# Attention stages of a small decoder: three jobs in flight, keys and queries projected in compact form, value parts side by side

## The chip, the cores and the metric

One Trainium2 chip, one NeuronCore of it. The metric is the time of one launch on the device, in microseconds, as the median of several runs. TensorE is called PE, VectorE DVE, ScalarE ACT, GpSimd POOL and SyncE SP, as in the profile.

## The reference, cut to what matters

Two decoder layers on x (8 batches x 128 tokens x 128 channels) and a context of 8 x 77 x 128. The change touches only the first two of the six sublayers:

```python
x = _layernorm(x + _L0_attn_ref(x, Wq, Wk, Wv))             # 16 heads of 8 channels, keys = 128 tokens
x = _layernorm(x + _L0_xattn_ref(x, ctx, ctx, Wq, bq, ...))  # 16 heads, keys = 77 context rows, biases, Wo
# each head: softmax(q k^T * scale) v
# then, untouched: top-2 mixture of 8 experts; a windowed top-32 attention; plain attention on ctx;
# a quantised feed-forward
```

## The kernel before, in words

Each engine has its own program, written out by hand, and the engines meet only in semaphores. Nothing reorders the instructions: what stands first on an engine runs first.

The attention works on pairs of batches (u = 0..3, p = 0 and 1 within the pair). Its 16 heads lie in 4 groups (g) of 4 (j). In a tile qT or kT a head has 32 partitions: the bf16 high part of its 8 channels, the low part, the high part again, and at row 24 (MAXROW) the row maximum, so that one bf16 matmul over 32 rows yields products of float32 quality and subtracts the maximum. The weights wq, wk, wq2, wk2 are stored with these 32 columns per head (512 columns), so one operand of one batch is four float32 matmuls of 128 columns (`project`). ACT then writes a bf16 copy with only some rows kept (`keep_high`), and DVE (self) or POOL (cross) subtracts it from the projection, which leaves high and low parts in their rows (`split_self`, L498).

After that, for each batch: `max_scores` (PE, four banks, one for each j), `row_maxes` (DVE, four reductions), `turn_maxes` (PE), `lower_queries` (DVE), `exp_scores` (PE), `exps_of` (ACT, four exponentials of 128x512, float32), then the low part of the probabilities: `low_probs` on POOL for j = 0 and 1, `split_probs` on DVE for j = 2 and 3. `weigh` (PE) multiplies high and low probabilities with high and low values, four matmuls of 9 columns for each head. A reciprocal, a product, a residual sum and a layernorm (its power on POOL) end the job.

`attention_round(s, c)` interleaves one self job s (a pair) and one cross job c. `rounds` issues: self of pair 0 alone; three times self of pair t+1 with cross of pair t, in a hardware loop; cross of pair 3 alone. Inputs of each pair are fetched by SP when their tile comes free. x2 is copied by POOL into x2_all; the router and the rest of the kernel begin behind that.

## Time and profile before

| | |
|---|---|
| median of 3 runs | 461.77 us (457.49 to 461.92) |
| the profiled execution | 457.7 us, its span on the core 455.9 us |
| PE / DVE / ACT / POOL busy | 291.5 / 320.1 / 168.7 / 185.9 us |
| first matmul | 10.51 us |
| end of the last cross layernorm | 178.9 us |

The profile is of one execution. Busy time is a sum over stages with different limits; only the stretch from 10.5 to 178.9 us is attention, and what follows is left as it is by the change.

### The profile page before, as it was taken

How to read it: one execution, taken by the hardware profiler on the slowest of the kernel's cores; microseconds unless marked ns; L12 is line 12 of the kernel's file. 1: busy time of each engine (PE TensorE's matmuls, PEld its weight loads, DVE VectorE, ACT ScalarE, POOL GpSimd, SP SyncE). 2: the span in 40 equal slices, each digit the busy share in tenths (PEclk: the TensorE clock that was granted, in tenths of full speed). 3: DMA queues.
4: the chain of work that ended last, by engine and by line, in shares of the span. 5: the costliest groups of instructions: out<-in, count | busy, mean ns of one | idle time of the engine just before them, and what ended most of it. 6: DMA issues, size and time to landing. Idle time of an engine off the chain costs nothing.

```text
span 455.9 us, 10401 instructions
## 1 busy us (share of the span) xinstructions
PE 291.5 (64%) x3613; PEld 235.3 (52%) x3613; DVE 320.1 (70%) x1383; ACT 168.7 (37%) x316; POOL 185.9 (41%) x256
## 2 busy tenths in 40 slices
PE   0579599779868658269950576377866786575322
PEld 0458378559646546149850254356754575464001
DVE  0678777886886573875006546999999999636685
ACT  0334352253443331023320257356655564122341
POOL 5041372364344541077750414556655555101001
PEclk9958656755955755569995658666777665565555
DMA  7700000100010000024612000000000000000001
GB/s 282 241 14 12 20 4 13 30 12 12 0 30 0 23 1 24 1 57 143 185 61 93 0 1 3 1 2 2 1 0 0 0 0 1 0 1 0 1 0 46
DMA packets 13616, 15.01 MB, mean 33 GB/s; under 512 B 3663, under 2 KB 10425, under 8 KB 13459
## 3 DMA queue, kind: packets, MB, share of 16 engines
q1 hardware_dynamic: 12563, 12.75, 8.9%
q0 software_dynamic: 1024, 1.89, 1.4%
q8 instruction: 16, 0.26, 0.2%
q14 instruction: 13, 0.11, 0.1%
HBM read 11.18 MB, written 3.67 MB: 33 GB/s over the span
## 4 chain that ended last, share of the span: by engine, by line
DVE 39%; PE 30%; issue 13%; POOL 8%; ACT 4%; DMA 3%; SPq 1%; DVEq 1%; POOLq 0%; ACTq 0%
DVE hT L1757 11%; DVE best L1755 9%; PE bank L680 6%; POOL parts_all L490 5%; PE bank L893 4%; DVE self_max L1394 3%; PE bank L906 3%; PE bank L842 2%; PE bank L938 2%; DMA wa<-pack_a 1%; PE bank L763 1%; PE bank L762 1%; DVE h_max L1865 1%; DVE x_all L1684 1%; PE bank L748 1%
## 5 line engine op out<-in xcount | busy, mean ns | idle before, releaser
L1757 DVE MATCH_REPLACE8 hT<-best,hT 128x96 f32<-128x96 f32 x192 | 44.0, 241 | 0.0
L490 POOL TENSOR_TENSOR parts_all<-probs_odd 128x512 bf16<-128x512 f32 (+1 forms) x16 | 20.0, 1269 | 44.6 <-ACT probs_odd L1146 44.6
L1001 PE MATMUL bank<-wa,kept 128*96 128x128 f32 x64 | 13.5, 380 | 34.3 <-DVE kept L1767 34.3
L1755 DVE MAX8 best<-hT 128x8 f32<-128x96 f32 x192 | 32.9, 243 | 0.0
L680 PE MATMUL bank<-xT_in,wa 128*128 128x128 f32 x128 | 24.1, 374 | 10.5 <-DMA wa<-pack_a 10.5
L1146 ACT ACTIVATE probs_odd<-bank 128x512 f32<-128x512 f32 (+1 forms) x32 | 16.4, 596 | 34.2 <-PE bank L734 34.2
L1001 PEld LDWEIGHTS bank<-wa,kept 128*96 128x96 f32 x64 | 10.1, 173 | 36.5 <-DVE kept L1767 36.2
L538 POOL TENSOR_TENSOR rstd<-var,neg_half 128x4 f32<-128x4 f32 x8 | 8.2, 1031 | 50.5 <-DVE var L1678 50.5
L680 PEld LDWEIGHTS bank<-xT_in,wa 128*128 128x128 f32 x128 | 23.4, 287 | 10.5 <-issue 10.5
L1010 PEld LDWEIGHTS bank<-vw,hid 96*32 96x32 f32 x512 | 23.4, 155 | 8.6 <-ACT hid L1266 8.6
L1010 PE MATMUL bank<-vw,hid 96*32 96x17 f32 x512 | 24.3, 216 | 5.6 <-ACT hid L1266 5.6
L524 POOL DMA_INDIRECT uT<-xb_dram,pair x16 | 17.8, 1110 | 18.2 <-issue 17.6
L1409 DVE TENSOR_TENSOR parts_all<-probs_all 128x512 bf16<-128x512 f32 (+1 forms) x16 | 21.2, 1366 | 5.5 <-ACT probs_all L1146 5.5
L490 POOL TENSOR_TENSOR parts_all<-probs_all 128x512 bf16<-128x512 f32 (+1 forms) x16 | 22.2, 1408 | 6.2 <-ACT probs_all L1146 6.2
L1266 ACT ACTIVATE hid<-bank 96x512 f32<-96x512 f32 x16 | 9.3, 592 | 33.9 <-PE bank L1001 33.9
L587 POOL TENSOR_TENSOR parts_all<-best,probs_all 128x768 f32<-128x768 f32 x8 | 11.9, 1486 | 23.1 <-DVE best L1755 23.1
L1394 DVE TENSOR_REDUCE self_max<-bank 128x4 bf16<-128x512 f32 x32 | 19.9, 688 | 0.6 <-PE bank L708 0.6
L498 POOL TENSOR_TENSOR cross_qT<-q_full,cross_q_high 128x512 bf16<-128x512 f32 x8 | 9.1, 1157 | 25.8 <-ACT cross_q_high L1127 25.7
L1409 DVE TENSOR_TENSOR parts_all<-probs_odd 128x512 bf16<-128x512 f32 (+1 forms) x16 | 14.7, 960 | 6.6 <-ACT probs_odd L1146 6.6
L530 POOL DMA_INDIRECT y_dram<-k_all,pair x16 | 15.8, 987 | 7.2 <-issue 4.6
L893 PE MATMUL bank<-xbT,w_in 128*128 128x256 f32 x64 | 17.5, 421 | 1.9 <-ACT xbT L1198 0.9
L1666 DVE COPY k_all<-bank 128x256 f32<-128x256 f32 x8 | 3.4, 424 | 21.2 <-PE bank L906 21.2
(324 smaller groups left out, 1032.6 us busy)
## 6 DMA issues: line engine op xcount, KB each, us to landing
w_in<-w SPq DMA_DIRECT2D x16, 256.0 KB, 2.8
wb<-pack_b SPq DMA_DIRECT2D x1, 1405.5 KB, 9.2
y_dram<-x3T_all SPq DMA_DIRECT2D x2, 512.0 KB, 6.5
xb_dram<-x_all SPq DMA_DIRECT2D x16, 64.0 KB, 1.6
got_all<-y_dram SPq DMA_DIRECT2D x2, 512.0 KB, 4.3
wa<-pack_a SPq DMA_DIRECT2D x1, 776.0 KB, 6.2
wa<-pack_a SPq DMA_DIRECT2D x1, 641.5 KB, 4.5
xT_in<-x_cols SPq DMA_DIRECT2D x8, 64.0 KB, 1.9
```

Source lines behind the costliest of these rows:

```text
L490: g.tensor_tensor(p_low[at][j][0:K], probs[at][j][0:K], p_high[at][j][0:K], ALU.subtract).then_inc(S("probs01_ready"), 1)
L524: g.indirect_dma_start(out=xb_all[:, e, h, :], out_offset=None, in_=xb_dram, in_offset=bass.IndirectOffsetOnAxis(ap=pair[:, e, h:h + 1], a ...
L530: g.indirect_dma_start(out=y_dram, out_offset=bass.IndirectOffsetOnAxis(ap=pair[:, e, h:h + 1], axis=0), in_=yb_all[:, e, h, :], in_offset ...
L680: last = mm(bank[dst_bank][:, gi * width:(gi + 1) * width], w[:, gi * P:(gi + 1) * P], src[:], start=True, stop=True)
L893: last = mm(bank[2 + 2 * p + c // 2][:, (c % 2) * CAP:(c % 2 + 1) * CAP], w1_in[p][:, c * P:(c + 1) * P], xbT[p][:], start=True, stop=True)
L1001: last = pe.transpose(bank[3 + h][0:SEEN, i * P:(i + 1) * P], kept[p][:, 4 * h + i, :], ident)
L1010: last = mm(bank[5][32 * q:32 * q + 32, h * (HE + 1):(h + 1) * (HE + 1)], keptT[:, q // 2 * 4 + gi * 2 + q % 2, 32 * j:32 * j + 32], vw[p] ...
L1146: sc.activation((probs_all, probs_odd)[at][0:K, j * G * T:(j + 1) * G * T], bank[j][0:K, :], ACT.Exp, scale=SCALE[share.a]).then_inc(S("ex ...
L1394: v.tensor_reduce(maxes[a][p][:, :, 32 * j + MAXROW], bank[j][:, 0:G * K].rearrange("q (g k) -> q g k", g=G), AX.X, ALU.max).then_inc(S("m ...
L1409: v.tensor_tensor(p_low[at][j][0:K], probs[at][j][0:K], p_high[at][j][0:K], ALU.subtract).then_inc(S("probs23_ready"), 1)
L1755: step = v.max(best[p][:, r, i, :], src[:, i, :])
L1757: step = v.match_replace(work[p][:, i, :], best[p][:, r, i, :], src[:, i, :], TAKEN)
```

## The change

**Jobs.** A job is one kind of attention on one pair. The eight jobs run in the order self 0, self 1, self 2, cross 0, self 3, cross 1, cross 2, cross 3. A stage holds up to four of them in different phases, without a loop: w is projected, y has its row maxima found, x is exponentiated and weighed, z is finished (cross: output projection; both: layernorm). A job moves on by one phase with each stage, so there are 11 stages, numbered 0 to 10 in what follows; stages 2 to 7 have a w, a y and an x. q, k and v tiles exist three times. `max_scores` uses banks 0 and 1 in turn, `exp_scores` banks 2 and 3, projections and turned maxima banks 4 and 5 (WORK), weighing and output projection banks 6 and 7 (SUMS).

**Projection.** The 128 real columns of each weight are copied once into a narrow tile (ACT for self, DVE for cross). For a pair one float32 matmul of 256 (or 154) columns gives q or k in compact form (`compact`); ACT takes the bf16 high part, DVE the low part (`low_parts`), both 128 x 256, the cross biases being added here; and `select` spreads them into the 32-row form by 8 matmuls with bf16 selection matrices for each of q and k of a pair. ACT copies the result to qT and kT (`keep_parts`, four copies of 128x512 for a self pair). The two rounding passes of 128x512 per operand and batch are gone (ACT `keep_high`, DVE `split_self` and `add_bias`, POOL L498).

**Values.** High and low values lie side by side (18 columns), so `weigh` has two matmuls per head in place of four, and DVE adds the two halves with a reduction (`add_parts`). The value bias of the cross attention and bo are turned into one row once (`find_output_bias`), which POOL adds to x1 (`add_output_bias`).

**Splits of probabilities.** POOL takes j = 0, 1, 2, DVE j = 3 alone.

**Loads.** All of x is loaded at the start, transposed and plain, ahead of the second part of the weights (896 KB, where 128 KB of x and 77 KB of context stood), and the context once; the loads in the loop are gone. Layernorm powers are one instruction for a pair, and x2 is written straight into x2_all.

```diff
+        qT_of = [sb(f"qT{i}", [P, G, 2, T], BF16) for i in range(3)]
+        kT_of = [sb(f"kT{i}", [P, G * 2 * T], BF16) for i in range(3)]
+        v_of = [[sb(f"v{i}{p}", [P, HEADS, 2, HD + 1], BF16) for p in (0, 1)] for i in range(3)]
+        ORDER = [("self", 0), ("self", 1), ("self", 2), ("cross", 0), ("self", 3), ("cross", 1), ("cross", 2), ("cross", 3)]
...
+            sp.dma_start(xT_all[:, 2 * T:TOK].rearrange("d (b t) -> d b t", b=B - 2), x_cols[2:B].rearrange("b d t -> d b t")
+                         ).then_inc(S("xT_more_loaded"), 16)
+            sp.dma_start(x_all[:], x_rows.rearrange("b t d -> t b d")).then_inc(S("x_loaded"), 16)
             sp.dma_start(wa[:, COLS_A["wq2"][0]:WIDTH_A], pack_a[:, COLS_A["wq2"][0]:WIDTH_A]).then_inc(S("wa2_loaded"), 16)
...
+            def select(job, what):
+                width = 2 * (T if what == "q" else job.K)
+                if what == "q":
+                    pe.wait_ge(S("low_ready"), job.i * 2 + 2)
+                for half in (0, 1):
+                    if what == "k":
+                        pe.wait_ge(S("kept_parts"), job.i * 4 + half + 1)
+                    for gi in (2 * half, 2 * half + 1):
+                        out = bank[WORK[half]][:, (gi % 2) * width:(gi % 2 + 1) * width]
+                        mm(out, sel[what][0][:, gi, :], high_of[what][:, 0:width], start=True, stop=False)
+                        last = mm(out, sel[what][1][:, gi, :], low_of[what][:, 0:width], start=False, stop=True)
+                    last.then_inc(S("selected"), 1)
...
-                        mm(out_h, p_high[at][j][0:K, gi, :], v_high[a][p][0:K, h, :], start=True, stop=False)
-                        mm(out_h, p_high[at][j][0:K, gi, :], v_low[a][p][0:K, h, :], start=False, stop=False)
-                        mm(out_h, p_low[at][j][0:K, gi, :], v_high[a][p][0:K, h, :], start=False, stop=False)
-                        last = mm(out_h, p_low[at][j][0:K, gi, :], v_low[a][p][0:K, h, :], start=False, stop=True)
+                        mm(out_h, p_high[p][j][0:K, gi, :], v_h, start=True, stop=False)
+                        last = mm(out_h, p_low[p][j][0:K, gi, :], v_h, start=False, stop=True)
```

The order on PE in a stage, all lines of it new, with the calls of one condition put on one line (ahead of `compact` PE waits for v_ready of job i-1 and qm_ready of job i-2, and a cross w has its x1 turned there by `turn_x1`):

```python
            def stage(z, x, y, w):
                if x: exp_scores(x, 0, 0)
                if y: max_scores(y, 0, 0)
                if z and z.a == "cross": turn_attention(z)
                if w:
                    compact(w, "k"); compact(w, "q")
                if x: exp_scores(x, 0, 2)
                if z and z.a == "cross": output_projection(z)
                if y: max_scores(y, 0, 2)
                if w: select(w, "q")
                if x: weigh(x, 0, 0); exp_scores(x, 1, 0)
                if y: max_scores(y, 1, 0)
                if w: select(w, "k")
                if x: weigh(x, 0, 2); exp_scores(x, 1, 2)
                if w: project_values(w, 0); project_values(w, 1)
                if y: max_scores(y, 1, 2)
                if x: weigh(x, 1, 0)
                if y: turn_maxes(y, 0, w)
                if x: weigh(x, 1, 2)
                if y: turn_maxes(y, 1, w)
```

**Where it moves instructions.** DVE, before, from the middle of a round: the last row maximum of the self job, the biases, the low values of both jobs, the first maximum of the cross job. (ISA and REGISTER_ALU rows compute what to wait for.)

```order
L1394 TENSOR_REDUCE self_max<-bank 128x4
L1380 TENSOR_TENSOR k_full<-bank,wa 128x308 x2
L1386 REGISTER_ALU
L1387 TENSOR_TENSOR self_v_low<-bank,self_v_high 128x16x8
L1386 REGISTER_ALU
L1387 TENSOR_TENSOR self_v_low<-bank,self_v_high 128x16x8
L1386 ISA
L1387 TENSOR_TENSOR cross_v_low<-bank,cross_v_high 77x16x8
L1386 REGISTER_ALU
L1387 TENSOR_TENSOR cross_v_low<-bank,cross_v_high 77x16x8
L1393 ISA
L1394 TENSOR_REDUCE cross_max<-bank 128x4
```

It holds no split of probabilities; those of the same two jobs stand together behind all their maxima.

DVE in the changed kernel, stage 6 (w = cross 2, y = cross 1, x = self 3, z = cross 0): L1389 are row maxima of y, L1378 low parts of w, L1403 splits of x, L1409 `add_parts` of x, L1430 to L1446 sum and statistics of z.

```order
L1389 TENSOR_REDUCE max<-bank 128x4 x2
L1378 SCALAR_TENSOR_TENSOR low_k<-bank,bias_k,high_k 128x154
L1378 SCALAR_TENSOR_TENSOR low_q<-bank,bias_q,high_q 128x256
L1403 TENSOR_TENSOR parts_all<-probs_all 128x512
L1430 TENSOR_TENSOR got_all<-bank,got_all 128x128 x2
L1389 TENSOR_REDUCE max<-bank 128x4 x2
L1441 BN_STATS cross_stats<-got_all 128x6 x2
L1444 BN_AGGR cross_mv<-cross_stats 128x2 x2
L1446 TENSOR_SCALAR cross_var_eps<-cross_mv 128x2
L1389 TENSOR_REDUCE max<-bank 128x4 x2
L1409 TENSOR_REDUCE head_sums<-bank 128x144
L1403 TENSOR_TENSOR parts_all<-probs_odd 128x512
```

The maxima of one job now stand in pairs, with splits, statistics and low parts of three other jobs between them.

ACT, before, in a round: all copies of both jobs stand ahead of the first exponential.

```order
L1127 ACTIVATE cross_q_high<-q_full,wa 128x512
L1136 ACTIVATE self_v_high<-bank 128x16x8 x2
L1130 ACTIVATE cross_k_high<-k_full,wa 128x308 x2
L1136 ACTIVATE cross_v_high<-bank 77x16x8 x2
L1142 ISA
L1145 ISA
L1146 ACTIVATE probs_odd<-bank 77x512
```

ACT in the changed kernel, stage 4 (w = self 3, x = self 2): L1137 are exponentials, L1105 the compact high parts, L1120 and L1122 `keep_parts`, L1127 high values.

```order
L1137 ACTIVATE probs_all<-bank 128x512 x2
L1105 ACTIVATE high_k<-bank 128x256
L1105 ACTIVATE high_q<-bank 128x256
L1137 ACTIVATE probs_all<-bank 128x512 x2
L1120 ACTIVATE qT<-bank 128x512 x2
L1137 ACTIVATE probs_odd<-bank 128x512 x2
L1122 ACTIVATE kT<-bank,is_max 128x512 x2
L1137 ACTIVATE probs_odd<-bank 128x512 x2
L1127 ACTIVATE v<-bank 128x16x8 x2
```

The second batch's exponentials now stand behind the copies of another job's q and k.

## Rows read from the trace of the kernel before

**Rows 1.** Page, part 1: busy time of each engine.

```profile
PE 291.5 (64%) x3613; PEld 235.3 (52%) x3613; DVE 320.1 (70%) x1383; ACT 168.7 (37%) x316; POOL 185.9 (41%) x256
```

**Rows 2.** Windows: each round of attention, and all behind it (us; busy per engine; PEclk; DMA; GB/s).

```profile
0.00:10.50 10.50, 0.00 (x0) 0.02 (x1) 0.27 (x1) 0.00 (x0) 5.82 (x26) 1.00 0.79 278
10.50:36.90 26.40, 18.10 (x255) 16.11 (x256) 17.12 (x35) 9.57 (x17) 6.50 (x6) 0.70 0.38 126
36.90:75.30 38.40, 31.25 (x492) 25.91 (x491) 29.86 (x69) 15.62 (x33) 16.67 (x18) 0.63 0.05 11
...
113.30:151.20 37.90, 26.84 (x470) 20.91 (x469) 29.80 (x68) 13.75 (x31) 16.86 (x19) 0.63 0.03 9
151.20:178.90 27.70, 20.43 (x260) 16.23 (x261) 15.52 (x35) 8.71 (x19) 10.57 (x12) 0.62 0.04 11
178.90:455.90 277.00, 164.08 (x1653) 130.65 (x1653) 197.64 (x1111) 105.71 (x186) 112.59 (x159) 0.65 0.09 26
```

**Rows 3.** Timeline of DVE, rounds 0, 1 and 2: start, us, line, names, count, idle before.

```profile
20.54 2.49 DVE L1394 TENSOR_REDUCE self_max<-bank 128x4 bf16<-128x512 f32 x4 [0.56 <-PE bank L708]
...
49.70 1.64 DVE L1394 TENSOR_REDUCE cross_max<-bank 128x4 bf16<-128x308 f32 x4 [0.31 <-PE bank L708]
...
110.62 0.48 DVE L1459 BATCH_NORM_STATS2 self_stats<-y_sum 128x6 f32<-128x128 f32 x2
...
111.66 0.59 DVE L1365 TENSOR_SCALAR x<-got_all,cross_mv,cross_rstd 128x128 f32<-128x128 f32 x2
```

**Rows 4.** Lines one by one, DVE, POOL and ACT: duration ns min/median/max.

```profile
L1409 DVE TENSOR_TENSOR parts_all<-probs_odd x16: 679/720/1528, 27.0 to 166.3; 128x512 bf16<-128x512 f32 x8, 77x512 bf16<-77x512 f32 x8
L1409 DVE TENSOR_TENSOR parts_all<-probs_all x16: 691/1520/1528, 29.1 to 169.2; 128x512 bf16<-128x512 f32 x8, 77x512 bf16<-77x512 f32 x8
...
L490 POOL TENSOR_TENSOR parts_all<-probs_odd x16: 1035/1262/1514, 26.1 to 165.7; 128x512 bf16<-128x512 f32 x8, 77x512 bf16<-77x512 f32 x8
...
L1402 DVE TENSOR_TENSOR self_qT<-self_qT,bank x8: 675/680/689, 24.0 to 130.7; 128x512 bf16<-128x512 bf16 x8
...
L1387 DVE TENSOR_TENSOR self_v_low<-bank,self_v_high x8: 283/284/284, 22.9 to 123.1; 128x128 bf16<-128x128 f32 x8
...
L1666 DVE COPY k_all<-bank x8: 420/424/425, 209.8 to 234.0; 128x256 f32<-128x256 f32 x8
...
L1146 ACT ACTIVATE probs_odd<-bank x32: 583/595/617, 25.4 to 165.5; 128x512 f32<-128x512 f32 x16, 77x512 f32<-77x512 f32 x16
...
L1127 ACT ACTIVATE self_q_high<-bank,wa x8: 683/687/688, 15.3 to 114.8; 128x512 bf16<-128x512 f32 x8
```

**Rows 5.** Lines one by one, PE: float32 128x256 and bf16 128x384 matmuls.

```profile
L893 PE MATMUL bank<-xbT,w_in x64: 379/379/793, 198.0 to 230.0; 128*128 128x256 f32 x64
...
L982 PE MATMUL bank<-mask_bf,ident_bf x16: 326/413/528, 274.0 to 372.9; 128*128 128x384 bf16 x16
```

**Rows 6.** Windows of PE in round 2: us, busy, granted clock, DMA, GB/s.

```profile
79.00:81.00 2.00, 2.00 (x20) 1.00 0.00 0
97.00:99.00 2.00, 1.71 (x55) 0.50 0.00 0
```

**Rows 7.** Timeline of PE: first and last of 16 weighing matmuls of one j.

```profile
95.61 0.19 PE L748 MATMUL bank<-cross_v_high,probs_odd 77*128 77x9 bf16 x1
...
96.03 0.17 PE L751 MATMUL bank<-cross_v_low,parts_all 77*128 77x9 bf16 x1
```

**Rows 8.** Timeline of DVE and POOL at the end of attention.

```profile
171.97 0.49 DVE L1426 TENSOR_TENSOR got_all<-bank,cross_rec 128x128 f32<-128x128 f32 x2
...
178.58 0.35 DVE L1365 TENSOR_SCALAR x<-got_all,cross_mv,cross_rstd 128x128 f32<-128x128 f32 x1 [0.16 <-POOL cross_rstd L482]
...
177.50 1.05 POOL L482 TENSOR_TENSOR cross_rstd<-cross_var_eps,neg_half 128x1 f32<-128x1 f32 x2 [7.37 <-DVE cross_var_eps L1472]
```

**Rows 9.** Timeline of PE at the start, and a window of all engines there.

```profile
10.51 5.62 PE L680 MATMUL bank<-xT_in,wa 128*128 128x128 f32 x32 [10.51 <-DMA wa<-pack_a]
...
8.00:10.50 2.50, 0.00 (x0) 0.02 (x1) 0.00 (x0) 0.00 (x0) 0.00 (x0) 1.00 1.01 427
```

More of the change, by code:

```diff
@@ L341, in decoder_kernel, with __init__ @@
         COLS4 = [slice(0, TOK // 2), slice(TOK // 2, TOK)]
[L343 to L360 removed]
+        class Job:
+            def __init__(self, i, a, u):
+                self.i, self.a, self.u = i, a, u
+                self.K = KEYS[a]
+                self.set = i % 3
@@ L405, in _ @@
+            sp.wait_ge(S("pool_consts"), 27)
             for h in (0, 1):
@@ L518, in _ @@
+            stages(stage)
+            pool.wait_ge(S("pool_consts"), 28)
             pool.wait_ge(S("y_zeroed"), 32)
@@ L1179, in _, with keep_high @@
-            act.wait_ge(S("wa_loaded"), 16)
-            rounds(act, attention_round)
+            def keep_high(job, what):
+                width = 2 * (T if what == "q" else job.K)
+                src = bank[WORK[0] if what == "q" else WORK[1]][:, 0:width]
+                act.wait_ge(S("compacted"), job.i * 2 + (2 if what == "q" else 1))
+                if job.a == "self":
+                    ins = sc.activation(high_of[what][:, 0:width], src, ACT.Copy)
+                else:
+                    act.wait_ge(S("bias_loaded"), 128)
+                    ins = sc.activation(high_of[what][:, 0:width], src, ACT.Identity, bias=bias_col[what][:])
+                ins.then_inc(S("high_ready"), 1)
@@ new lines, in keep_parts @@
+            def keep_parts(job, what):
+                width = 2 * (T if what == "q" else job.K)
+                to = qT_of[job.set][:] if what == "q" else job.kT_all()
+                for half in (0, 1):
+                    act.wait_ge(S("selected"), job.i * 4 + (0 if what == "q" else 2) + half + 1)
+                    dst = to[:, 2 * half:2 * half + 2].rearrange("p g b t -> p (g b t)")
+                    src = bank[WORK[half]][:, 0:2 * width]
+                    if what == "q":
+                        ins = sc.activation(dst, src, ACT.Copy)
+                    else:
+                        ins = sc.activation(dst, src, ACT.Identity, bias=is_max[:])
+                    ins.then_inc(S("kept_parts"), 1)
@@ new lines, in _ @@
+            act.wait_ge(S("wa_loaded"), 16)
+            sc.activation(is_max[:], A("k_bias"), ACT.Copy, scale=-1.0).then_inc(S("high_ready"), 1)
+            act.wait_ge(S("high_ready"), 1)
+            for what in ("k", "q"):
+                sc.activation(narrow["self"][what][:].rearrange("d (h r) -> d h r", r=HD),
+                              A(WEIGHT["self"][what]).rearrange("d (h r) -> d h r", r=32)[:, :, 0:HD], ACT.Copy
+                              ).then_inc(S("self_narrow"), 1)
+            stages(stage)
```

847 lines of the change are left out of this document (381 added, 466 removed).

## The prediction

> **What bounds the kernel now.** Start with the page's busy times [rows 1]: DVE leads with 320.1 of 455.9 us, and no engine is full. Then cut the span at the rounds of attention [rows 2]. Attention runs from 10.5 to 178.9 us: 26.4 us for self of pair 0 alone, three mixed rounds of 37.9 to 38.4 us (two jobs each, so 19 us a job), 27.7 us for the last cross job. DVE works 29.8 us of a mixed round's 38, 17.1 of the first 26.4 and 15.5 of the last 27.7. All of attention holds 122 us of DVE work in 168 us. DVE is thus the nearest to a bound, and 46 us are its waits on chains through PE, ACT and POOL, above all in the two rounds with one job. Behind 178.9 us lie 277.0 us that the change leaves alone.
>
> **DVE's work, part by part.** A row maximum of a self job follows the one before it at 0.60 us (four take 2.49), of a cross job at 0.39 [rows 3]: 4.8 and 3.15 us for the eight of a pair, as before. The roundings of q and k were four 128x512 passes of 0.68 for a self pair; they become two of 128x256 from PSUM, 0.42 each by the 128x256 copy [rows 4], 0.75 together. Low values stay (0.5). Splits fall from four to two a job. Such a split takes 0.68 us alone and 1.52 beside POOL's [rows 4]; since POOL now splits during most of a stage I take 1.45, 2.9 a job. `add_parts` is new: 288 elements a partition, by the cross maximum's 308 at 0.39, 0.4 each. One reciprocal and one product for two batches: 0.7. `lower_queries` 2 x 0.68. Residual sum and statistics 1.5 (a pair of bn_stats is 0.48 [rows 3]), layernorm 0.6, cross sum 0.55. Summed by stage (0 and 1 together, then 2 to 10): 8.7, 13.4, 13.9, 12.3, 12.4, 13.9, 10.7, 11.2, 6.7, 2.3, in all 105 us against 122.
>
> **The other engines in a full stage.** ACT: eight exponentials at 0.52 (0.60 each, overlapping), four copies of 128x512 at 0.66, two of 128x256 at about 0.42, values 0.5: 8.4 us. POOL: six splits of 1.04 alone to 1.51 us [rows 4] and a power (two take 1.05 [rows 8]): 7 to 9.7. PE's clock decides its price: in round 2 it is granted 1.00 (2.4 GHz) among the dense float32 projections and 0.50 (1.2 GHz) while scores and weighing wait for each other [rows 6]; a round's mean is 0.63 [rows 2]. The dense projections go, so I take 1.2 GHz. A selection matmul of 256 bf16 columns is then 0.21 us by one column a cycle (384 columns last 0.33 to 0.53 with the drain [rows 5]): 16 make 3.4 us. Two compact float32 matmuls at 0.38 to 0.79 [rows 5]: 0.8. Weighing: 16 matmuls pass in 0.44 us [rows 7], and a j now has 8: 1.8 a job in place of 3.5. Scores, turned maxima and values some 4: PE 10 us. So no engine but DVE comes near the stage's length, and what matters is where DVE, which takes its list in order, meets a late partner.
>
> **One stage walked through** (w, y, x, z all self; t = 0 when DVE ends `lower_queries` of y, batch 1, of the stage before; a hop between engines 0.15 us). DVE: sum and statistics to 1.5, two maxima to 2.7, layernorm of z to 3.3, low parts to 4.05 (PE had compacted w by 1.1, ACT rounded by 1.75: hidden), split of batch 0 to 5.55, two maxima to 6.75. Bank 0 is free only now: PE's next scores, as in round 0 where DVE sat 0.56 us [rows 3], let the maxima go on from 7.35 to 8.55. **First stall 0.6.** PE meanwhile selected q (4.2 to 6.05), ACT copied it (to 6.85) and took batch 1's first two exponentials (to 7.9). PE selects k behind those scores, 7.3 to 9.1, then weighs: `add_parts` can start at 9.65. **Second stall 1.1.** ACT copies k to 9.9 and only then takes the last two exponentials, to 11.1: the split of batch 1 starts there. **Third stall 1.0.** Then low values to 13.1, maxima to 14.3, `lower_queries`, `add_parts`, division, `lower_queries` to 16.7. So 13.9 busy, 2.7 to 2.8 waiting.
>
> **The other stages**, the same way. A cross y makes the maxima 1.65 cheaper, but the chain over k does not shorten as much: stage 4, 15.9. In stages 3 and 7 w is the cross job whose x1 comes out of that same stage's layernorm; its transposes, copy and compact matmuls (0.45 + 0.45 + 0.7, a second float32 pass and hops) stand ahead of DVE's low parts: plus 2.7 to 3. In stage 6 z is cross: plus 2.3 of sum and statistics, 1.0 of it inside stalls. That gives 14.9, 19.4, 15.9, 16.8, 16.6, 18.2 for stages 2 to 7, 12.5 for 8 and 9.8 for 9 (POOL's six splits). Stage 10 is the end that took 6.6 us from the division at 171.97 to the last layernorm at 178.93 [rows 8]; without the two bias matmuls and one of two powers, 5.2. Stages 0 and 1 have nothing to hide behind: one pass compact to low values 7.8, the output bias 0.6, then a job's maxima between another's selections: 19.6. Sum 148.9 us.
>
> **The start.** PE waits for the second part of the weights, landing before 10.51 us [rows 9]. Up to then 278 GB/s x 10.5 us = 2.9 MB moved [rows 2], of which 1.8 MB was issued up to and including those weights. Now 2.5 MB is. If they keep their turn they land at 9.5; if as much of the later loads slips in as before, 0.7 MB more at 427 GB/s [rows 9] makes 12.2. I take 11.5. ACT's narrow copies and DVE's selection matrices (six small copies behind POOL's clearing) fit ahead of it.
>
> **Sum.** 11.5 + 148.9 = 160.4 against 178.9: minus 18.5. POOL's copy of x2 ahead of the router goes: minus 0.5. The profiled execution took 457.7, so 438.7. It was the lower end of three runs (median 461.77, 4.1 above it); I put the forecast at 440.
>
> **A rule of the skill.** The fast and the slow split in [rows 4] are what the Trainium skill's "SBUF — State Buffer", section "Who interferes with whom", describes: a VectorE tensor_tensor with both inputs in SBUF contends with a GpSimd instruction that reads SBUF, and whoever comes first holds the read interface for the whole instruction. It speaks against this change, which keeps POOL splitting for two thirds of a stage. The rows price it: at 1.45 a split as here; were every split to cost 0.68, some 1.5 us a stage, 10 to 12 us in all, would go, and the time be about 429. So the rule is in the forecast.
>
> **Rivals.**
> *A, DVE full.* The stalls close because PE runs at 2.4 GHz. Walked again with 0.11 us a selection, a stage is 0.8 shorter (k is kept at 9.2, the split starts at 10.3): 433. If also the hops and stalls vanish, the stages 2 to 10 cost their DVE work plus 6 us of tail waits: 11.5 + 18 + 103 = 132, hence 411. For: in a mixed round DVE is busy 29.8 of 38 with two jobs, and three hide more. Against: the three stalls come from the order of the lists, and the clock shortens them by 0.8 of 2.7 alone. A page of the skill, "TensorE: Matmul & The Clock Gate", Part 1, says that the default is throttled and activity releases it; the windows agree in that 1.00 stands at the dense projections only [rows 6].
> *B, no gain:* the jobs are not in flight in effect, since each in-order queue passes the slowest job's wait on to the two others. Then a job costs what it did, 19 us, and fill and drain are as now: eight x 19 plus 16 for fill and drain is the 168 us of before: 458 to 462. For: B needs only 2 us more a stage than my walk. Against: DVE's work itself shrank by 17 us.
> *C, slower:* ACT's four copies of 128x512 for w (2.8 us at 0.69 [rows 4]) fall wholly on the path of x's exponentials in each of the eight stages, where my walk has about half of them there, and with them POOL's batch-1 splits start late: DVE would wait 3.3 us more a stage. It decides from 2.9 us more a stage on: (178.9 + 4.6 - 160.4) / 8. 8 x 3.3 = 26: 466. Against: in the walk PE, not ACT, is late at k, and ACT has 8.4 us of work in 16.7.
>
> **How the numbers follow.** Forecast (stages of 15 to 18 us, 427 to 452): 0.74. A in its full form, under 427: 0.13. B: 0.08. C: 0.05. The bounds of the unknowns are minus 2 to plus 0.7 us for the start, minus 11 for the splits, minus 7 for the clock, and plus 12 for stalls half as long again. Range 420 to 454: it leaves out the better half of A, and B and C. A measurement of this kernel, whose runs differ by 1%, tells about 1%. Faster by over 1%: 0.90; within 1%: 0.05; slower: 0.05.
>
> **What the new profile would show.** First matmul at 9.5 to 12.2 us; last cross layernorm near 160; from there 276 to 277 us to the end. Full stages of 15 to 19 us on DVE, longest those of stages 3 and 7. DVE waiting for ACT's exponentials at the batch-1 split and for PE at `add_parts`, each about 1 us; PE's granted clock 0.5 to 0.6 in attention; splits on DVE near 1.4 us, on POOL 1.3. The forecast is wrong if a full stage's DVE idle time is under 1 or over 5 us, if the stages 0 and 1 cost far from 20, or if the 277 us behind attention change.

## The result and the profile after

The changed kernel takes 445.99 us (median of 4 runs, 444.67 to 446.99), the kernel before, timed beside it on the same chip, 459.63 (4 runs, 455.73 to 461.92): a ratio of 0.973, 95% interval 0.969 to 0.977. That is 12.3 us less by the ratio; the forecast was 440. Its profiled execution took 444.67 us with a span of 442.8, where the prediction's sum said 438.7. One execution of the kernels below, the profiled one of the kernel with its gaps filled (435.10 us), is in a slower state, and no ratio uses it.

The page, part 1, beside [rows 1]:

```profile
PE 282.4 (64%) x2979; PEld 217.3 (49%) x2979; DVE 302.2 (68%) x1347; ACT 175.0 (40%) x333; POOL 179.0 (40%) x250
```

PE issues 634 matmuls fewer, yet its busy time falls by 9 us only. DVE has 18 us less.

Windows of all engines, cut at the end of each stage (when DVE ends the second `lower_queries`; stages 0 and 1 together, then 2, 3 and so on to 10, then all behind attention), beside [rows 2]:

```profile
0.00:11.90 11.90, 0.00 (x0) 0.02 (x1) 1.99 (x9) 1.99 (x4) 6.98 (x32) 1.00 0.73 214
11.90:32.44 20.54, 17.15 (x110) 10.37 (x110) 9.10 (x19) 8.22 (x19) 0.00 (x0) 0.83 0.59 202
32.44:48.59 16.15, 14.31 (x166) 10.29 (x162) 11.32 (x22) 8.97 (x18) 6.16 (x6) 0.50 0.01 1
48.59:68.56 19.97, 13.49 (x162) 10.00 (x162) 14.16 (x29) 8.14 (x18) 7.97 (x8) 0.50 0.01 2
68.56:85.23 16.67, 13.32 (x160) 10.08 (x160) 12.27 (x29) 7.99 (x17) 6.79 (x7) 0.50 0.01 2
85.23:101.89 16.66, 13.94 (x164) 10.48 (x164) 13.60 (x30) 8.12 (x19) 8.27 (x9) 0.50 0.00 1
101.89:117.81 15.92, 13.13 (x167) 10.06 (x166) 11.46 (x30) 8.32 (x20) 7.53 (x8) 0.61 0.06 18
117.81:136.75 18.94, 13.34 (x164) 10.20 (x164) 12.82 (x30) 7.93 (x19) 8.29 (x9) 0.50 0.01 2
136.75:149.23 12.48, 8.57 (x135) 6.42 (x134) 9.89 (x25) 4.70 (x12) 7.17 (x8) 0.50 0.08 22
149.23:160.17 10.94, 5.76 (x93) 4.37 (x92) 6.13 (x16) 3.69 (x9) 6.41 (x7) 0.50 0.04 11
160.17:165.10 4.93, 4.03 (x16) 3.23 (x17) 2.08 (x11) 1.09 (x3) 0.69 (x1) 0.50 0.12 34
165.10:442.80 277.70, 165.41 (x1652) 131.80 (x1652) 197.39 (x1111) 105.83 (x186) 112.73 (x158) 0.63 0.08 25
```

Attention ends at 165.1 us, where it ended at 178.9: 13.8 less. What lies behind it takes 277.7, where it took 277.0. In the full stages DVE is busy 11 to 14 of 16 to 20 us. The granted clock is 0.50 (1.2 GHz) in all of them but stage 6.

Stage 4 on DVE (w, x and z self, y cross), its main rows (start, us, line, names, count, idle before and its releaser), beside [rows 3] and the walk in the prediction:

```profile
69.80 0.86 DVE L1389 TENSOR_REDUCE max<-bank 128x4 bf16<-128x308 f32 x2
70.72 2.05 DVE L1366 TENSOR_SCALAR got_all<-y_sum,self_mv,self_rstd 128x128 f32<-128x128 f32 x2
...
73.36 0.88 DVE L1403 TENSOR_TENSOR parts_all<-probs_all 128x512 bf16<-128x512 f32 x1
...
76.62 0.87 DVE L1389 TENSOR_REDUCE max<-bank 128x4 bf16<-128x308 f32 x2 [1.61 <-PE bank L689]
78.86 0.46 DVE L1409 TENSOR_REDUCE head_sums<-bank 128x144 f32<-128x288 f32 x1 [1.37 <-PE bank L738]
80.51 1.14 DVE L1403 TENSOR_TENSOR parts_all<-probs_odd 128x512 bf16<-128x512 f32 x1 [1.19 <-ACT probs_odd L1137]
...
84.55 0.68 DVE L1397 TENSOR_TENSOR qT<-qT,bank 128x512 bf16<-128x512 bf16 x1
```

All three stalls of the walk are there, in its order: PE's scores (1.61; 0.76 in stages 2 and 3), PE's weighing ahead of `add_parts` (1.37), ACT's exponentials ahead of the batch-1 split (1.19). What the walk has not is in the second line: the two layernorm instructions of a self job take 2.05 us, not 0.6. POOL in the same stretch:

```profile
69.97 0.71 POOL L466 TENSOR_TENSOR self_rstd<-self_var_eps,neg_half 128x2 f32<-128x2 f32 x1 [4.83 <-DVE self_var_eps L1446]
70.65 3.03 POOL L472 TENSOR_TENSOR parts_all<-probs_all 128x512 bf16<-128x512 f32 x3
```

POOL ends the power that the layernorm needs at 70.68, and in the same moment starts three splits, up to 73.68. One by one (duration ns min/median/max), the layernorm of self and of cross jobs, and the splits of DVE and POOL, beside [rows 4]:

```profile
L1366 DVE TENSOR_SCALAR got_all<-y_sum,self_mv,self_rstd x8: 750/1064/1077, 51.0 to 120.9; 128x128 f32<-128x128 f32 x8
L1366 DVE TENSOR_SCALAR x_all<-got_all,cross_mv,cross_rstd x8: 327/332/346, 114.8 to 164.8; 128x128 f32<-128x128 f32 x8
L1403 DVE TENSOR_TENSOR parts_all<-probs_all x8: 858/1143/1333, 36.4 to 151.1; 128x512 bf16<-128x512 f32 x4, 77x512 bf16<-77x512 f32 x4
...
L472 POOL TENSOR_TENSOR parts_all<-probs_all x24: 1034/1038/1047, 33.0 to 150.9; 128x512 bf16<-128x512 f32 x12, 77x512 bf16<-77x512 f32 x12
```

The same instruction takes 0.33 us where POOL has no split beside it and 1.06 where it has. At the start, the first matmul, beside [rows 9]:

```profile
11.91 1.19 PE L658 MATMUL bank<-x_all,w_self_k 128*128 128x256 f32 x2 [11.91 <-DMA wa<-pack_a]
```

### The profile page after: what moved, and what is told of

It reads as the page before. It is cut to its first block, busy times and chain, and to the rows that moved or that the text cites. A ratio compares the mean times of both kernels' runs of the same rounds, so it can differ in the third digit from the quotient of the medians.

```text
span 442.8 us, 8741 instructions
## 1 busy us (share of the span) xinstructions
PE 282.4 (64%) x2979; PEld 217.3 (49%) x2979; DVE 302.2 (68%) x1347; ACT 175.0 (40%) x333; POOL 179.0 (40%) x250
## 4 chain that ended last, share of the span: by engine, by line
DVE 47%; PE 32%; issue 8%; ACT 6%; DMA 4%; POOL 2%; SPq 0%; DVEq 0%; POOLq 0%; ACTq 0%
DVE hT L1710 12%; DVE best L1708 9%; PE bank L881 4%; PE bank L894 3%; DVE max L1389 3%; PE bank L670 3%; DVE parts_all L1403 3%; PE bank L714 3%; PE bank L658 2%; PE bank L671 2%; DMA wa<-pack_a 2%; PE bank L830 2%; PE bank L926 2%; DVE got_all L1366 2%; DVE qT L1397 2%
## 5 line engine op out<-in xcount | busy, mean ns | idle before, releaser
L472 POOL TENSOR_TENSOR parts_all<-probs_all 128x512 bf16<-128x512 f32 (+1 forms) x24 | 24.4, 1038 | 44.3 <-ACT probs_all L1137 44.3
L1389 DVE TENSOR_REDUCE max<-bank 128x4 bf16<-128x512 f32 (+1 forms) x64 | 34.4, 580 | 8.1 <-PE bank L689 7.9
L472 POOL TENSOR_TENSOR parts_all<-probs_odd 128x512 bf16<-128x512 f32 (+1 forms) x24 | 24.9, 1056 | 18.3 <-ACT probs_odd L1137 18.2
L1137 ACT ACTIVATE probs_all<-bank 128x512 f32<-128x512 f32 (+1 forms) x32 | 17.3, 591 | 29.8 <-PE bank L714 29.5
L989 PEld LDWEIGHTS bank<-wa,kept 128*96 128x96 f32 x64 | 10.2, 175 | 36.7 <-DVE kept L1720 36.4
L1137 ACT ACTIVATE probs_odd<-bank 128x512 f32<-128x512 f32 (+1 forms) x32 | 17.3, 591 | 11.8 <-PE bank L714 11.8
L568 POOL TENSOR_TENSOR parts_all<-best,probs_all 128x768 f32<-128x768 f32 x8 | 11.9, 1485 | 22.5 <-DVE best L1708 22.5
L714 PE MATMUL bank<-qT,kT 32*128 32x128 bf16 (+1 forms) x256 | 19.6, 301 | 2.1 <-ACT probs_odd L1137 1.0
L881 PE MATMUL bank<-xbT,w_in 128*128 128x256 f32 x64 | 18.7, 444 | 1.9 <-ACT xbT L1198 0.9
L511 POOL DMA_INDIRECT y_dram<-k_all,pair x16 | 15.8, 985 | 8.2 <-DVE k_all L1619 4.6
L738 PE MATMUL bank<-v,parts_all 128*128 128x18 bf16 (+1 forms) x256 | 17.9, 175 | 0.0
L689 PE MATMUL bank<-kT,qT 32*128 32x128 bf16 (+1 forms) x256 | 17.1, 274 | 0.7 <-DVE max L1389 0.7
L1203 ACT ACTIVATE hT<-bank 128x512 f32<-128x512 f32 x16 | 9.6, 597 | 19.7 <-PE bank L881 19.7
```

The source lines that it names most:

```text
L472: g.tensor_tensor(p_low[p][j][0:job.K], probs[p][j][0:job.K], p_high[p][j][0:job.K], ALU.subtract).then_inc(S("probs012_ready"), 1)
L689: last = mm(bank[j % 2][:, gi * job.K:(gi + 1) * job.K], job.qT(p)[rows, gi, :], job.kT(p)[rows, gi, :], start=True, stop=True)
L714: last = mm(bank[2 + j % 2][0:job.K, gi * T:(gi + 1) * T], job.kT(p)[rows, gi, :], job.qT(p)[rows, gi, :], start=True, stop=True)
L738: last = mm(out_h, p_low[p][j][0:K, gi, :], v_h, start=False, stop=True)
L881: last = mm(bank[2 + 2 * p + c // 2][:, (c % 2) * CAP:(c % 2 + 1) * CAP], w1_in[p][:, c * P:(c + 1) * P], xbT[p][:], start=True, stop=True)
L989: last = pe.transpose(bank[3 + h][0:SEEN, i * P:(i + 1) * P], kept[p][:, 4 * h + i, :], ident)
```

## The experiments

Twelve kernels ran in three groups, each group on one chip beside seven runs of the kernel before (medians 457.52, 458.96 and 458.71 us). All ratios are to those; the changed kernel's is 0.973. Where a difference from the changed kernel is given in us, it is the difference of the ratios times 459. Beside it stands the length of stages 3 to 8 in the profiled execution, from the start of the second `lower_queries` of stage 2 to that of stage 8. It leaves out stages 0 and 1, which differed by 2 us between executions of the same code there, and the part behind attention, which took 275.2 to 279.3 us in kernels that don't touch it. The lengths also hold what the granted clock did: in the changed kernel it rose to 1.00 once in stages 2 to 8, in stage 6, and in other kernels elsewhere or not at all.

| kernel | ratio | us from changed | stages 3 to 8, us |
|---|---|---|---|
| changed | 0.973 | | 100.6 |
| POOL held back | 0.960 | -6.0 | 96.1 |
| four weighings | 0.982 | +4.1 | 106.0 |
| order on PE and ACT | 0.963 | -4.7 | 98.9 |
| splits 2:2 | 0.966 | -3.4 | 98.9 |
| start | 0.966 | -3.2 | 100.7 |
| selection twice | 0.980 | +3.0 | 106.1 |
| POOL, order and start | 0.942 | -14.4 | 94.3 |
| the same, splits 2:2 | 0.946 | -12.8 | 96.8 |
| the same, gaps filled | 0.936 | -17.0 | 91.5 |
| the same, both | 0.941 | -15.1 | 94.2 |

**Jobs in flight.** Is the number of jobs the cause of the gain, or only the smaller work? One job alone:

```diff
-            known = [None] * 3 + JOBS + [None] * 3
-            for i in range(len(JOBS) + 3):
-                stage(*known[i:i + 4])
+            for job in JOBS:
+                stage(None, None, None, job)
+                stage(None, None, job, None)
+                stage(None, job, None, None)
+                stage(job, None, None, None)
```

> The changed kernel with one job in flight: each job passes its four phases before the next begins. Same instructions. Theory 'depth' (the gain comes from jobs hiding each other's chains): a self job needs about 8 us for projection, 10 for maxima, 12 for exponentials and weighing, 4 for the end; eight jobs about 270 us in place of 153, so some 560 us in all. Theory 'smaller work' (the compact forms and halved weighing bring most of the gain): well under 500 us.

Measured 511.95 us, ratio 1.119 (1.115 to 1.124). Two jobs, the compact projection of the next beside the weighing of the one before, and the maxima of the next beside the residual sum of the one before:

```diff
+            before = None
+            for job in JOBS + [None]:
+                stage(None, before, None, job)
+                stage(before, None, job, None)
+                before = job
```

> The changed kernel with two jobs in flight (projection of one beside exponentials of the other, then maxima of the one beside the end of the other); same instructions, one more wait of PE for lowered queries. Theory 'depth': about 23 us a job, 480 to 490 us, slower than the kernel before, although each job's work is smaller. Theory 'smaller work': between the two kernels, 446 to 460 us.

Measured 476.35 us, ratio 1.042 (1.037 to 1.047). From the `lower_queries` of one self job to that of the next DVE takes 27.7 us (28.61 to 56.30) with one in flight and 23.0 (28.59 to 51.59) with two; the stages 3 to 7 of the changed kernel are 17.6 each on average. The mixed rounds of before took 19 us a job [rows 2]. The smaller work alone, with one or two jobs in flight, is therefore slower than before; by the ratios the changed kernel is 32 us faster than with two jobs. Depth was priced too high in the expectations all the same, above all for one job (512 measured, some 560 expected). These are two schedules out of many: the smaller work in the interleaving of the kernel before, which has two jobs in flight too, was not run.

**POOL held back during the self layernorm.** One wait, for POOL to start its splits after the two layernorm instructions:

```diff
                 if z and z.a == "self":
                     power(z)
+                    pool.wait_ge(S("x1_ready"), z.n(1))
                 if x:
                     low_probs(x, 0)
```

> The changed kernel; POOL, ahead of its first split of a stage, waits until DVE has applied the layernorm of the self job z. Theory 'held up' (that layernorm takes 1.8 to 2.0 us for two instructions only because POOL's split holds an SBUF port they share): each of the four pairs falls to 0.6 us, and as they lie on DVE's path the time falls by 4 to 5.5 us, to 441 (ratio to before 0.962). Rival 'given back': DVE waits next for ACT's rounded keys or queries anyway, and the time stays within 1 us. Rival 'inherent': the pair keeps 1.8 us.

Measured 438.89 us (436.63 to 442.40), ratio 0.960 (0.955 to 0.965): 6.0 us under the changed kernel, with no work taken away. The first theory expected 441. Its layernorm line by line, and stage 4 of it:

```profile
L1367 DVE TENSOR_SCALAR got_all<-y_sum,self_mv,self_rstd x8: 336/340/346, 53.0 to 119.1; 128x128 f32<-128x128 f32 x8
```

```profile
71.54 0.60 DVE L1367 TENSOR_SCALAR got_all<-y_sum,self_mv,self_rstd 128x128 f32<-128x128 f32 x2
...
73.20 0.69 DVE L1404 TENSOR_TENSOR parts_all<-probs_all 128x512 bf16<-128x512 f32 x1 [0.40 <-ACT probs_all L1138]
```

The pair is back at 0.60 us. The split behind it runs in 0.69 instead of 0.88, but DVE now waits 0.40 for its exponentials. Stages 3 to 8 are 4.5 us shorter in all.

**The value parts apart again.** Four weighing matmuls of 9 columns a head in place of two of 18:

```diff
-                        mm(out_h, p_high[p][j][0:K, gi, :], v_h, start=True, stop=False)
-                        last = mm(out_h, p_low[p][j][0:K, gi, :], v_h, start=False, stop=True)
+                        for half in (0, 1):
+                            for part in (0, 1):
+                                last = mm(out_h[:, half * (HD + 1):(half + 1) * (HD + 1)],
+                                          (p_high, p_low)[part][p][j][0:K, gi, :],
+                                          job.v(p)[0:K, h, half, :], start=(part == 0), stop=(part == 1))
```

> The changed kernel with four weighing matmuls of 9 columns per head again, in place of two of 18; all else equal, the sum over the two halves too. 0.44 us more of PE for each j, 3.5 a job. Theory 'on the path' (add_parts waits for PE in each stage): 0.9 to 1.3 us a stage, plus 7 to 10 us in all, 453 to 456. Rival 'hidden' (PE has slack in a stage of 16 us with 13 busy): within 2 us of 446.

Measured 448.62 us, ratio 0.982 (0.979 to 0.986): 4 us slower than the changed kernel. The work added is 14 us and not the 28 that the expectation's 3.5 a job come to: a j gets 8 matmuls more, half of the 16 that pass in 0.44 us [rows 7], and the weighing keeps PE busy for 33.5 us where it was 19.9. The time lies between the two expectations. Stages 3 to 8 are 5.4 us longer. In stage 4 DVE's waits on PE grow by 0.42 each:

```profile
78.05 0.87 DVE L1391 TENSOR_REDUCE max<-bank 128x4 bf16<-128x308 f32 x2 [2.03 <-PE bank L689]
80.71 0.46 DVE L1411 TENSOR_REDUCE head_sums<-bank 128x144 f32<-128x288 f32 x1 [1.79 <-PE bank L739]
```

Of a job's four weighing calls one stands ahead of each of those two waits; the two others pass beside DVE's own work.

**The order on PE and ACT.** Scores for the third maxima pair ahead of weighing, and the last exponentials ahead of the key copies:

```diff
                 if w:
                     select(w, "q")
                 if x:
-                    weigh(x, 0, 0)
                     exp_scores(x, 1, 0)
                 if y:
                     max_scores(y, 1, 0)
-                if w:
-                    select(w, "k")
                 if x:
-                    weigh(x, 0, 2)
+                    weigh(x, 0, 0)
                     exp_scores(x, 1, 2)
+                if w:
+                    select(w, "k")
+                if x:
+                    weigh(x, 0, 2)
...
-                if w:
-                    keep_parts(w, "k")
                 if x:
                     exps_of(x, 1, 2)
+                if w:
+                    keep_parts(w, "k")
```

> The changed kernel, with TensorE scoring the maxima of batch 1 (first pair) ahead of the weighing, the last score pair for the exponentials ahead of the key selection, and ScalarE taking the last two exponentials ahead of the copies of the selected keys. In the changed kernel VectorE stands 0.8 us at the third maxima pair and 1.19 us at the batch-1 split in each full stage, both for these pieces. If those waits are on the path and nothing else is late, 8 stages give up to 1.2 to 1.6 us each: 434 to 437. If the keys and value parts, now later on ScalarE, become the next wait, 1 us a stage comes back at the value parts: 443 to 446.

Measured 440.68 us, ratio 0.963 (0.958 to 0.968): 4.7 us under the changed kernel, between the two expectations. Stage 4:

```profile
75.45 0.87 DVE L1390 TENSOR_REDUCE max<-bank 128x4 bf16<-128x308 f32 x2 [1.20 <-PE bank L689]
79.20 0.46 DVE L1410 TENSOR_REDUCE head_sums<-bank 128x144 f32<-128x288 f32 x1 [2.88 <-PE bank L738]
79.58 0.68 DVE L1404 TENSOR_TENSOR parts_all<-probs_odd 128x512 bf16<-128x512 f32 x1
```

The wait at the split is gone, 0.41 of the one at the maxima too, and the split runs in 0.68 beside an idle POOL. But `add_parts`, which stands in front of the split, now waits 2.88 us in place of 1.37: 1.51 of the 1.60 taken away comes back one instruction earlier, and what the stage gains is mostly the shorter split. Stages 3 to 8 are 1.8 us shorter. The rival was right that a wait would take its place, and wrong on the place. Of the rest of the timed 4.7 us the profiled execution shows 2.3 behind attention (275.4 in place of 277.7), where nothing was changed, so 4.7 is more than this edit can be shown to bring.

**Splits shared 2:2.** GpSimd takes pieces 0 and 1, VectorE 2 and 3:

```diff
-                for j in (0, 1, 2):
+                for j in (0, 1):
                     pool.wait_ge(S("exp_ready"), job.before(p) * 4 + (j + 1))
...
-                dve.wait_ge(S("exp_ready"), job.before(p) * 4 + J)
-                v.tensor_tensor(p_low[p][3][0:job.K], probs[p][3][0:job.K], p_high[p][3][0:job.K], ALU.subtract
-                                ).then_inc(S("probs3_ready"), 1)
+                for j in (2, 3):
+                    dve.wait_ge(S("exp_ready"), job.before(p) * 4 + j + 1)
+                    v.tensor_tensor(p_low[p][j][0:job.K], probs[p][j][0:job.K], p_high[p][j][0:job.K], ALU.subtract
+                                    ).then_inc(S("probs3_ready"), 1)
```

> The changed kernel with the splits shared 2:2 again: GpSimd takes pieces 0 and 1 of each batch, VectorE pieces 2 and 3. One split more of 1.14 us on VectorE for each of 16 batches is 18 us more of its work. Theory 'the moved split is on VectorE's path': 455 to 464, so that this part alone is worth more than the whole change. Rival 'it fills stalls': VectorE waits 0.97 and 1.19 us a stage for pieces of weighing, which GpSimd's third split delays, and these would shrink: 446 to 452. With fewer splits on GpSimd the self layernorm pair may also fall from 1.8-2.05 to 0.6 us.

Measured 442.93 us (441.52 to 444.71), ratio 0.966 (0.962 to 0.970): not 10 to 18 us slower, but 3.4 us faster. Both expectations fell. Stage 4:

```profile
74.11 1.27 DVE L1404 TENSOR_TENSOR parts_all<-probs_all 128x512 bf16<-128x512 f32 x2
...
77.38 0.87 DVE L1389 TENSOR_REDUCE max<-bank 128x4 bf16<-128x308 f32 x2 [1.21 <-PE bank L689]
79.21 0.46 DVE L1410 TENSOR_REDUCE head_sums<-bank 128x144 f32<-128x288 f32 x1 [0.96 <-PE bank L738]
80.17 1.29 DVE L1404 TENSOR_TENSOR parts_all<-probs_odd 128x512 bf16<-128x512 f32 x2 [0.49 <-ACT probs_odd L1137]
```

Two splits take 1.29 us when POOL has ended its two, where one beside POOL's third takes 1.14, so DVE pays 0.15 us for a whole split more. Each of the three waits is 0.4 to 0.7 shorter, but not because POOL has less to do: in the changed kernel its third piece of batch 0 is done at 73.68, and PE begins to weigh with it at 78.20 only. Stage 5 shows where the gain comes from, as the granted clock is 0.50 in it in both kernels. The changed kernel, whose stage 5 begins at 85.23:

```profile
93.50 1.29 DVE L1389 TENSOR_REDUCE max<-bank 128x4 bf16<-128x512 f32 x2 [1.41 <-PE bank L689]
...
96.74 1.14 DVE L1403 TENSOR_TENSOR parts_all<-probs_odd 77x512 bf16<-77x512 f32 x1 [1.22 <-ACT probs_odd L1137]
```

The splits shared 2:2, stage 5 beginning at 85.03:

```profile
93.30 1.29 DVE L1389 TENSOR_REDUCE max<-bank 128x4 bf16<-128x512 f32 x2 [0.99 <-PE bank L689]
...
96.05 1.36 DVE L1404 TENSOR_TENSOR parts_all<-probs_odd 77x512 bf16<-77x512 f32 x2 [0.74 <-ACT probs_odd L1137]
```

The third maxima pair starts 8.27 us into the stage in both: PE's scores come when they came, and DVE, which has one split more behind it, waits less for them. What moves is the split of batch 1, which starts 11.02 us into the stage in place of 11.51. DVE's first piece is now piece 2, for which one of ACT's last two exponentials is enough, so the added work lies in what was a wait, and the stage is 0.27 shorter. In stage 4 the granted clock rose to 1.00 from 78.3 to 81.7 us besides, as it did not in the changed kernel, and half of the key selections pass at 0.11 us in place of 0.21; how much of that stage's 0.95 us is the split's is not shown. Stages 3 to 8 are 1.8 us shorter. Giving POOL the third piece gains nothing here. The self layernorm pair stays at 2.05, for POOL still begins beside it.

**Selection twice.** Each pair of selection matmuls is issued a second time into the same place (`for again in (0, 1):` around the two).

> The changed kernel with every selection matmul issued twice into the same place, with the same result. That is 8 more matmuls an operand at 0.21 us (256 columns) or 0.12 us (154): 1.7 us for each of 12 operands of 256 columns and 1.0 for each of 4 of 154, 24.6 us more of TensorE's work in the attention. Theory 'TensorE's selection is on the path, because VectorE's third maxima pair, the sums and the batch-1 split all wait for pieces behind it': most of it, 460 to 470. Rival 'VectorE's work is the bound and TensorE's is hidden': 446 to 452.

Measured 450.30 us (447.69 to 452.53), ratio 0.980 (0.974 to 0.986): 3.0 us slower than the changed kernel, and 5.4 more in stages 3 to 8 of the profiled execution. The time is within the rival's range, but 24.6 us is not what was added. The selections keep PE busy for 39.7 us here and for 27.3 in the changed kernel, 12.4 more, because the added work sped PE up. Stage 5, windows of PE (us, busy, clock, DMA share, GB/s), and first and last of the sixteen key selections:

```profile
94.00:98.00 4.00, 3.41 (x17) 0.50 0.02 4
98.00:99.00 1.00, 1.00 (x31) 0.65 0.00 0
99.00:101.00 2.00, 2.00 (x50) 1.00 0.00 0
```

```profile
99.17 0.24 PE L671 MATMUL bank<-high_k,sel_k 128*128 128x154 bf16 x1
...
100.18 0.23 PE L672 MATMUL bank<-low_k,sel_k 128*128 128x154 bf16 x1
```

PE had worked without a pause since 94.6 when the granted clock rose to 1.00 (2.4 GHz). Sixteen key selections then passed in 1.08 us, where the eight of the changed kernel need 1.0 at 0.125 each.

In stages 3 to 7 the selections take 24.7 us in place of 16.2. Of these 8.5 us 5.4 came through in the stages' length: stages 4 to 7 grew by 1.1 to 1.95 us each, and stages 3 and 8 (whose w is empty) not at all. So about two thirds of what is added to PE's selections is on the path. That they are hidden, as the rival has it, isn't shown; the time stays low mostly because less was added than was counted.

**The start.** The remaining tokens and the token rows are issued behind the second half of the first pack (two `dma_start` calls moved down one place).

> The changed kernel with the remaining transposed tokens and the token rows issued behind the second half of the first weight pack, which the start waits for (first matmul at 11.91 us on that transfer). If the pack lands earlier by the time the two transfers share the engines, 1 to 1.5 us: 444.5 to 445, and the first matmul at 10.5 to 10.9. If it is issue time or latency that sets it, no change; a wait for the tokens in the second stage would cost up to 1 us.

Measured 443.16 us (438.25 to 443.54), ratio 0.966 (0.964 to 0.969): 3.2 us under the changed kernel, twice what was expected. The pack now lands so early that the first matmul, at 8.8 us, waits for DVE's last selection matrix:

```profile
8.78 1.19 PE L658 MATMUL bank<-x_all,w_self_k 128*128 128x256 f32 x2 [8.78 <-DVE sel_k L1496]
```

11.91 less 8.78 is 3.1, about the timed gain; stages 3 to 8 keep their length. In this execution, the shortest of the five (438.25 us), stages 0 to 2 took 2.9 us less too (33.8 for 36.7), with the granted clock recorded at 1.00 for 17 us of them where it was for 7. Whether the moved transfers have a part in that is open.

**Together:** the wait of POOL, the order and the start.

> The changed kernel with three edits together: GpSimd waits for the self layernorm before its splits, the order of e1_order on TensorE and ScalarE, and the start order of e3_start. If the gains add: 438.9 for the first alone, less 6 to 10 for the order and 1 to 1.5 for the start, 428 to 432. If the waits give the gain back to each other, as at the batch-0 split where the first edit alone already showed 0.4 us, 434 to 438.

Measured 432.48 us (431.25 to 435.14), ratio 0.942 (0.938 to 0.946): 14.4 us under the changed kernel, where 6.0, 4.7 and 3.2 make 13.9. They add, in stages 3 to 8 too: 6.3 us, where 4.5 and 1.8 make 6.3. On top of it the 2:2 split:

> The kernel of the three edits together with the splits shared 2:2. Two splits of VectorE that run beside none of GpSimd's took 1.29 us together, one beside GpSimd's 1.14, so VectorE pays 0.15 us a batch more and GpSimd's last piece comes 1.0 us sooner. If what held for the changed kernel (442.9 against 446.0) holds here: 429 to 433. If the new order on TensorE has made GpSimd's third split harmless: 433 to 436.

Measured 432.44, ratio 0.946 (0.940 to 0.951): no difference in the time, and 2.5 us more in stages 3 to 8. In the new order DVE doesn't wait for ACT at the split of batch 1, so the second piece has no wait to fill; and POOL, held back for the layernorm, now splits batch 0 beside DVE, whose two pieces take 2.54 us in stage 4. The gap of stages 3 and 7, where w is the cross job that needs the x1 of the same stage, filled with pieces of x and y on all three engines:

```diff
                 if y:
                     row_maxes(y, 0, 0)
                 if z and z.a == "self":
                     layernorm_apply(z)
+                early = w is not None and w.i in (3, 7)
+                if early:
+                    row_maxes(y, 0, 2)
+                    split_probs(x, 0)
                 if w:
                     low_parts(w, "k")
```

> The kernel of the three edits together, and in the two stages in which the cross queries need the token rows that the same stage normalizes (the fourth and the eighth), maxima, exponentials and the batch-0 split of the other two jobs are taken ahead of the projection on all three engines. VectorE stood 1.78, 0.95 and 0.66 us there, 3.4 us a stage. If the pieces fill it: 5 to 6 us less, 426 to 428. If the pieces' own inputs come late, or the selection behind them ends the stage later: 430 to 434.

Measured 430.53 us (427.31 to 435.10), ratio 0.936 (0.931 to 0.942): the fastest kernel here, 6.4% under before and 3.8% under the changed one, though its lead on the three edits, 2.6 us by the ratios, is inside the intervals. It is in the range of the second expectation: the gap closes, and DVE's next wait grows. The stages show the effect: stage 3 takes 16.6 us and stage 7 15.8, where they took 18.4 and 17.4 without the edit; stages 4, 5 and 8, which the edit doesn't touch, keep 15.0, 15.7 and 12.5. In stage 3 the gap ahead of the low parts is gone and 3.22 us stand at `add_parts`:

```profile
49.93 0.59 DVE L1380 TENSOR_SCALAR got_all<-y_sum,self_mv,self_rstd 128x128 f32<-128x128 f32 x2
50.79 1.30 DVE L1403 TENSOR_REDUCE max<-bank 128x4 bf16<-128x512 f32 x2 [0.26 <-PE bank L690]
51.99 1.20 DVE L1417 TENSOR_TENSOR parts_all<-probs_all 128x512 bf16<-128x512 f32 x1
53.11 0.36 DVE L1392 SCALAR_TENSOR_TENSOR low_k<-bank,bias_k,high_k 128x154 bf16<-128x154 f32 x1
...
58.67 0.46 DVE L1423 TENSOR_REDUCE head_sums<-bank 128x144 f32<-128x288 f32 x1 [3.22 <-PE bank L739]
```

With both:

> Both together. If each brings what it should: 423 to 428. If they fill the same stalls: as the better of the two alone.

Measured 432.93, ratio 0.941 (0.934 to 0.947): no better, and its stages 3 to 8 are again 2.6 us longer than with the 3:1 split. The gap edit alone takes 2.8 us out of them.

## Why the prediction was right, and where it missed

**Mechanism.** The gain is all in attention and, as forecast, needs the third job in flight, in the schedules that were run. The lengths of stages 2 to 10 answer the prediction's list with 16.15, 19.97, 16.67, 16.66, 15.92, 18.94, 12.48, 10.94 and 4.93: 132.7 us for 129.3, none off by more than 1.3. Stages 3 and 7 are the longest, stage 3 with 19.97 above the 15 to 19 us of the list of signs. Stages 0 and 1 took 20.5 for 19.6, the start 11.9 for 11.5. Together attention ends 4.7 us later than forecast, and the part behind it took 277.7 in place of 276.5: 6.0 us in all.

**The term that was mis-sized: "layernorm 0.6" of a self job.** It is 1.8 to 2.05 a pair. The four pairs come to 5 us more than forecast, and the one wait that removes the contention gives back 4.5 in stages 3 to 8 and 6.0 in the time: 438.9, near the forecast. The walk took that price from [rows 3], where the pair ran beside a power of POOL, and no split. It had priced POOL's neighbourhood into the splits and nowhere else, and the layernorm is the one instruction that POOL itself sets off.

**An error the other way, "1.45 a split".** DVE's splits took 1.14 at the median; sixteen held 18.3 us, not 23.2. POOL's took 1.04 and not 1.3. So DVE's sum in the stages came out at 102.8 us, near the 105.5 of the list, though two of its terms were off by 5 us each, in opposite directions: that is luck. Stage by stage the list is up to 2.4 us off. It has 12.4 for stage 5, whose y is self, 13.9 for stage 6, whose y is cross, and 10.7 for stage 7; DVE was busy for 13.60, 11.46 and 12.82.

**Stalls.** Named rightly and in order: 0.6, 1.1 and 1.0 forecast; 0.62 to 1.61 (none in stage 6), 0.26 to 1.37 and 0.99 to 1.22 measured. DVE's idle time in stages 2 to 10 is 38.9 us (132.7 less 93.7), where the forecast's was 32.5 (129.3 less 96.8). The biggest single piece of this is stage 2, with 4.8 us idle for 1.5. Part of it is the list's 13.4 us of DVE work, of which 11.32 were there: stage 2 has no z, so neither the sum and statistics (1.5) nor the layernorm (0.6) of the walk. DVE comes early and waits 0.32 us for its first scores, 0.28 and 0.43 for ACT's high parts and 0.81 for the exponentials, ahead of the three stalls. No experiment took that stage apart, nor the last 1.1 of stage 9. The prediction called itself wrong if a full stage's idle time on DVE was over 5 us. It was 5.8 in stage 3 and 6.1 in stage 7; the prediction's own list has 5.5 and 7.5 there, so that sign contradicts its walk.

**The 3:1 split of probabilities.** The prediction counted "splits fall from four to two a job" as a saving on DVE. As the change has its order, sharing them 2:2 again is 1.8 us shorter in stages 3 to 8; with the three edits it is 2.5 longer. The saving exists only where DVE has no wait for ACT's exponentials that a second piece could fill.

**The rule on interference** (the Trainium skill's "SBUF — State Buffer", section "Who interferes with whom") was applied to the splits alone. What the trace shows of the layernorm, 0.33 us alone and 1.06 beside POOL, that section names too: a VectorE tensor_scalar can enter a two-port mode and then contend with GpSimd, and whichever was issued first keeps the shared ports to the end of its instruction. The trace agrees: each of the two layernorm instructions lasts about as long as one split of POOL (1.06 and 1.04 us).

**Rivals.** A, DVE full: the clock stayed at 0.50 but for 3.4 us in stage 6, and DVE was idle for 3 to 6 us in a full stage. B, no gain: 17.6 us a job against 19. It is the nearest to what happens with two jobs in flight (23.0). C, slower: ACT's copies were no more than the 1.22 us ahead of the batch-1 split. The clock was forecast rightly. PE's time counts in part: of 8.5 us of selections added in stages 3 to 7, 5.4 reached their length.

**The queue of the start.** "I take 11.5" between 9.5 and 12.2 was near enough (11.9), and the order of two transfers moved it by 3.1 us.

## What to carry to other kernels

A price read where the neighbour engine is idle holds only there: for each term of the sum ask what the other engine starts at that very moment, above all when the term's own input comes from that engine. Where two engines slow each other on the same kind of work, moving a piece from one to the other can save next to nothing (two alone 1.29 us, one beside the other 1.14). And a wait taken away by reordering one engine's list comes back at the next instruction that needs the postponed work, here 1.51 of 1.60 us at `add_parts`: read what stands ahead of the wait before moving anything. A shorter wait is not yet a gain either, since the waiting engine may only have come later: compare when the instruction behind the wait starts, counted from the start of its stage.
